# First two expert tiles begun inside the last attention period, with a new order of prologue, attention periods and last blending

### What is the reference?

```
qkv = x @ w_qkv                               # 128 -> 3 x 128
q_proj = elu1(q @ proj)  ; k_proj = elu1(k @ proj)      # elu1(x) = x + 1 where x > 0, else exp(x)
kv = sum over rows of k_proj * v ; k_sum = sum over rows of k_proj
attn = (q_proj @ kv) / (q_proj . k_sum + 1e-8)
x = layernorm(x + attn @ w_out + b_out)
scores = l2norm(x @ Wp.T) @ l2norm(sim).T / temperature
top 2 of 8 experts, softmax over the two scores
y_e = gelu(x @ W1[e] + b1[e]) @ W2[e] + b2[e]           # 128 -> 512 -> 128
x = layernorm(x + p1 * y_e1 + p2 * y_e2)
```

### What does the change do?

The kernel's arithmetic stays as it is. Its order changes in four places.

- Prologue: TensorE first multiplies a tile of zeros (that DVE writes) six times and, after the transposes of `w_qkv`, twice more; the four and six transposes of the identity that stood at the start and behind `values(0)` go. `values(0)` moves behind the first pair of key products; on DVE the low parts of the folded weights come ahead of the small work on `sim`.
- Periods: on TensorE `values`, the transposes of the key-value sums and the first key product of period s + 1 stand at the end of period s, ahead of `transpose_x2`; the second key product comes ahead of `gate`, and `rank` behind the first pair of query products. On DVE `top_two` stands behind the first key features and the first half of the heads, and the masked key-value sums ahead of `norm_rows`. On ACT `take_sums` precedes `take_x2`.
- Expert stage: the first two tiles are transposed, and the first one's `up` is done, within period 7. The four groups of heads of the last sequence stand together in round 2, third and fourth first. The tables of what is hung into the rounds move by one to three rounds. The rings grow to 20 and 16 tiles.
- End: the blending of sequence 6 begins at round 73 rather than 71.

```diff
-    XR = 16
-    YR = 12
+    XR = 20
+    YR = 16
...
-    PE_TAIL = {0: "gate6_num", 1: "num", 2: "attnT", 3: "rank6_mix", 6: "x2T", 7: "gate7", 10: "rank7"}
+    PE_TAIL = {4: "attnT", 5: "rank6_mix", 8: "x2T", 9: "gate7", 12: "rank7"}
...
-    Y_EARLY = 5
+    Y_EARLY = 4
-    C_AT = {0: 47, 1: 51, 2: 55, 3: 59, 4: 63, 5: 67, 6: 71}
+    C_AT = {0: 47, 1: 51, 2: 55, 3: 59, 4: 63, 5: 67, 6: 73}
...
             def keep_warm(n, bank):
                 for _ in range(n):
-                    nc.tensor.transpose(bank[:, 0:P], ident[:, :], ident[:, :])
+                    nc.tensor.matmul(bank[:, 0:P], squares[:, 0, :], squares[:, 0, :], start=True, stop=True)
...
+            pe.wait_ge(s_warm, 1)
+            keep_warm(6, B[0])
             pe.wait_ge(s_const, 10)
-            keep_warm(4, B[0])
...
-            values(0)
-            keep_warm(6, B[0])
             pe.wait_ge(s_fold_lo, 1)
-            for i in range(2):
-                for j in range(2):
-                    keys(0, i, j)
+            keys(0, 0, 0)
+            keys(0, 0, 1)
+            values(0)
+            keys(0, 1, 0)
+            keys(0, 1, 1)
...
                 sum_keys_values(s, 1)
+                if s + 1 == SEQS:
+                    up(0)
+                    transpose_tile(1)
+                if s + 1 < SEQS:
+                    values(s + 1)
+                transpose_sums(s)
+                if s + 1 < SEQS:
+                    keys(s + 1, 0, 0)
                 transpose_x2(r)
...
+                if i == 2:
+                    gate(SEQS - 2, 0)
+                    gate(SEQS - 2, 1)
+                    for t in (2, 3, 0, 1):
+                        numerators(SEQS - 1, t)
...
                 if q >= 0:
                     guard_norms(q)
-                    top_two(q)
                 normalize_heads(r, 0)
                 features(s, 0)
+                if q >= 0:
+                    top_two(q)
                 normalize_heads(r, 1)
...
+                if s == SEQS - 1:
+                    take_tile(0)
+                    take_w1(0)
+                mask_key_values(s)
                 norm_rows(r)
-                mask_key_values(s)
+                if s == SEQS - 1:
+                    take_tile(1)
+                    take_w1(1)
                 features(s, 3)
```

More of the change, by code:

```diff
@@ L338, in _ @@
                 load_tile(i)
-            for i in range(NT + 14):
+            for i in range(NT + 16):
                 if i == PADS_AT:
@@ L620, in rank, with transpose_tile, up, down @@
                 mm.then_inc(s_rank, 1)
+            def transpose_tile(i):
+                pe.wait_ge(s_xt[i % XR], 16 * (i // XR) + 16)
+                if i == 0:
+                    pe.wait_ge(s_relu, 4 * (SEQS - 1) + 3)
+                wait_if(pe, s_tT_sb, i)
+                nc.tensor.transpose(B[2][:, 0:P], xt[:, i % XR, 0:D], ident[:, :]).then_inc(s_tT, 1)
+            def up(i):
+                pe.wait_ge(s_w1_t, i + 1)
+                pe.wait_ge(s_tT_sb, i + 1)
+                wait_if(pe, s_gelu, i - 1)
+                if i == 0:
+                    pe.wait_ge(s_relu, 4 * SEQS)
+                for c in range(CH):
+                    mm = nc.tensor.matmul(B[i % 2][:, cols(c)], w1_t[:, i % WR, cols(c)], xtT[:, i % 2, :],
+                                          start=True, stop=True)
+                mm.then_inc(s_up, 1)
+            def down(i):
+                wait_listed(pe, i)
+                tab, j = listed(i)
+                offset = pe.value_load(tab[j:j + 1, 0:1], min_val=0, max_val=(E - 1) * F)
+                pe.wait_ge(s_gelu, i + 1)
+                wait_if(pe, s_y, i - 1)
+                if i == 0:
+                    pe.wait_ge(s_in_w2, 16)
+                if i == 0:
+                    pe.wait_ge(s_kv_bd, SEQS)
+                if i == 1:
+                    pe.wait_ge(s_attn, 2 * SEQS - 1)
+                for c in range(CH):
+                    rows = w2_sb[:, c * D:]
+                    mm = nc.tensor.matmul(B[3 + i % 2][:, 0:D], h[:, i % 2, cols(c)], rows[:, bass.ds(offset, D)],
+                                          start=(c == 0), stop=(c == CH - 1))
+                mm.then_inc(s_down, 1)
             def keep_warm(n, bank):
                 for _ in range(n):
-                    nc.tensor.transpose(bank[:, 0:P], ident[:, :], ident[:, :])
+                    nc.tensor.matmul(bank[:, 0:P], squares[:, 0, :], squares[:, 0, :], start=True, stop=True)
+            pe.wait_ge(s_warm, 1)
+            keep_warm(6, B[0])
             pe.wait_ge(s_const, 10)
-            keep_warm(4, B[0])
             pe.wait_ge(s_in_qkv, 32)
@@ L658, in _, with fold_gate @@
             sum_keys_values(0, 1)
-            pe.wait_ge(s_cols, 1)
-            nc.tensor.matmul(B[7][:, 0:E], wp_raw[:, :], simT[:, :], start=True, stop=True).then_inc(s_gfold, 1)
+            def fold_gate():
+                pe.wait_ge(s_cols, 1)
+                nc.tensor.matmul(B[7][:, 0:E], wp_raw[:, :], simT[:, :], start=True, stop=True).then_inc(s_gfold, 1)
+            values(1)
+            transpose_sums(0)
+            keys(1, 0, 0)
             for s in range(1, SEQS):
                 r, q = s - 1, s - 2
-                values(s)
-                transpose_sums(r)
-                if s == 1:
-                    pe.wait_ge(s_gw, 2)
+                pe.wait_ge(s_kv_bd, s)
+                keys(s, 0, 1)
                 if q >= 0:
+                    if s == 2:
+                        pe.wait_ge(s_gw, 2)
                     gate(q, 0)
                     gate(q, 1)
-                keys(s, 0, 0)
+                else:
+                    fold_gate()
+                    pe.wait_ge(s_gw, 1)
                 numerators(r, 0)
-                keys(s, 0, 1)
                 numerators(r, 1)
@@ L689, in _ @@
                 queries(s, 1, 1)
+                if s == SEQS - 1:
+                    transpose_tile(0)
                 sum_keys_values(s, 1)
[L691 to L706 removed]
@@ L820, in _ @@
             exps(0, 1)
+            exps(0, 2)
+            take_x(1)
+            exps(0, 3)
             act.wait_ge(s_cols_ps, 1)
@@ L1142, in _ @@
             x_low(1)
-            features(0, 3)
             dve.wait_ge(s_kv_mask, 1)
             mask_key_values(0)
+            features(0, 3)
             for s in range(1, SEQS):
```

140 lines of the change are left out of this document (53 added, 87 removed).

### What did one profiled run look like?

How to read it: one execution, slowest core, us unless ns; L and a number is a source line. 1 busy time by engine, 2 the same in 40 slices (tenths; PEclk the granted TensorE clock), 3 DMA queues, 4 the chain that set the end, 5 groups by cost and what they waited for, 6 DMA issues and landing times.

```text
span 326.2 us, 8830 instructions
## 1 busy us (share of the span) xinstructions
PE 287.1 (88%) x2550; PEld 256.0 (78%) x2550; DVE 214.1 (66%) x820; ACT 191.9 (59%) x511; POOL 173.4 (53%) x201
## 2 busy tenths in 40 slices
PE   5989899898989989897998999999999999999700
PEld 3768597776859677684887989999999999999700
DVE  1464768587785878867457576545545478888861
ACT  4475657565565656556335746565665566788842
POOL 2300215646476464657617567777765556677740
PEclk9999999999999999999879999999999999999955
DMA  5990101002121000340101123243330444554240
GB/s 153 335 262 4 34 3 58 27 26 60 33 66 34 27 28 29 93 98 27 42 2 41 53 76 101 79 121 94 108 102 34 142 129 134 161 177 149 88 162 32
DMA packets 23552, 27.92 MB, mean 86 GB/s; under 512 B 4248, under 2 KB 16580, under 8 KB 23506
## 3 DMA queue, kind: packets, MB, share of 16 engines
q1 hardware_dynamic: 19186, 18.82, 20.2%
q0 software_dynamic: 4320, 8.53, 7.4%
HBM read 16.17 MB, written 11.62 MB: 85 GB/s over the span
## 4 chain that ended last, share of the span: by engine, by line
PE 46%; issue 19%; POOL 16%; DVE 7%; DMA 5%; ACT 2%; DVEq 1%; POOLq 1%; SPq 1%; ACTq 0%
PE pair L704 16%; POOL routed_rows L381 10%; PE pair L724 8%; PE bank L724 8%; POOL rs L362 4%; PE bank L563 3%; PE pair L696 2%; POOL inv_norm L366 2%; DMA expert_rows<-y_sb,xt 1%; PE pair L494 1%; PE bank L636 1%; DMA x_tok<-in_L_attn_x_dram 1%; PE bank L606 1%; PE pair L496 1%; PE pair L495 1%
## 5 line engine op out<-in xcount | busy, mean ns | idle before, releaser
L856 ACT ACTIVATE h<-pair,w_t 128x128 f32<-128x128 f32 x284 | 81.2, 369 | 58.3 <-PE pair L704 58.3
L381 POOL DMA_INDIRECT routed_rows<-x,slot_of x64 | 65.1, 1018 | 56.1 <-issue 49.4
L404 POOL DMA_INDIRECT expert_rows<-y_sb,xt x71 | 71.9, 1013 | 36.3 <-DVE y_sb L1197 22.3
L704 PE MATMUL pair<-xtT,w_t 128*128 128x128 f32 x568 | 77.5, 280 | 1.2 <-DVE w_t L1188 1.2
L704 PEld LDWEIGHTS pair<-xtT,w_t 128*128 128x128 f32 x568 | 70.6, 196 | 2.0 <-DVE w_t L1188 1.8
L775 ACT ACTIVATE expo<-pair 128x1024 f32<-128x1024 f32 x32 | 32.8, 1026 | 33.5 <-PE pair L496 33.5
L1188 DVE COPY w_t<-w_sb 128x516 f32 x71 | 32.9, 463 | 24.7 <-issue 24.3
L724 PE MATMUL pair<-w_sb,h 128*128 x288 | 38.8, 279 | 0.4 <-ACT h L856 0.4
L724 PE MATMUL bank<-w_sb,h 128*128 x280 | 37.0, 275 | 0.0
L724 PEld LDWEIGHTS pair<-w_sb,h 128*128 128x128 f32 x288 | 35.8, 196 | 0.6 <-issue 0.6
L563 PEld LDWEIGHTS bank<-kv_bd,q_feat 128*128 128x128 f32 x256 | 32.9, 191 | 2.7 <-issue 0.3
(11 more groups left out here) (186 smaller groups left out, 472.9 us busy)
## 6 DMA issues: line engine op xcount, KB each, us to landing
xt<-routed_rows SPq DMA_DIRECT2D x71, 66.0 KB, 1.9
yb<-expert_rows SPq DMA_DIRECT2D x7, 512.0 KB
x_tok<-in_L_attn_x_dram SPq DMA_DIRECT2D x8, 256.0 KB, 3.0
w_sb<-in_L_ffn_W_dram SPq DMA_DIRECT2D x1, 2048.0 KB, 9.5
out_dram<-z SPq DMA_DIRECT2D x7, 256.0 KB, 2.1
expert_rows<-y_sb,xt POOLq DMA_INDIRECT x71, 2.3
routed_rows<-x,slot_of POOLq DMA_INDIRECT x64, 2.4
routed_rows<-pad_rows SPq DMA_DIRECT2D x8, 66.0 KB
```

Of the source, the lines that this page charges most:

```text
L381: pool.indirect_dma_start(out=xs_dram, out_offset=bass.IndirectOffsetOnAxis(ap=slot_of[:, s, t, k:k + 1], axis=0), in_=x2[:, s * T + t, :] ...
L404: pool.indirect_dma_start(out=y_dram, out_offset=bass.IndirectOffsetOnAxis(ap=xt_u[:, i % XR, D:D + 1], axis=0), in_=y_sb[:, i % YR, :], i ...
L704: mm = nc.tensor.matmul(B[i % 2][:, cols(c)], w1_t[:, i % WR, cols(c)], xtT[:, i % 2, :], start=True, stop=True)
L856: ins = nc.scalar.activation(h[:, i % 2, cols(c)], B[i % 2][:, cols(c)], ACT.Gelu, bias=w1_t[:, i % WR, F + c:F + c + 1])
```

### How long did it take before?

| | us |
|---|---|
| median of three runs | 329.66 (327.44 to 330.8) |
| profiled execution | 328.07 |
| its span, first to last instruction | 326.2 |
| TensorE busy, matmuls / weight loads | 287.1 / 256.0 |
| DVE / ACT / POOL busy | 214.1 / 191.9 / 173.4 |

### What happened to the run time?

The kernel now needs 4.8% less time.

The changed kernel takes **313.36 us** (median of four runs, 312.71 to 315.15), against 329.83 for the kernel before in the same runs: a ratio of 0.952 with a 95% interval of 0.9455 to 0.9584. Its profiled execution took 312.71 us with a span of 311.0, so the spans differ by 326.2 - 311.0 = 15.2 us. In the runs further down the ratios leave out single executions far above the rest of their kernel, which the medians count (318.15 us without the zero products, 500.79 us with the small rings).

A forecast was written before the change was run, and what follows sets the result against it. It took full TensorE rounds, a four-engine loop making TensorE wait for x2, and idle time plus a lowered clock as bounds. 2.2 + 6.0 + 7.4 - 0.6 = 15.0 off the 329.66 median gave 314.7 us, range 310 to 321.

The forecast's parts named there:

- Prologue: Start of the kernel: key products directly behind the fold, first exps at 11.95 rather than 13.27; 2.2 us saved, bounds 0.5 and 3.0.
- the rival of the early clock: Prologue: zero products raise TensorE's clock before the fold, whose 3.4 us become 1.7; time 313.0, chance 0.14.
- Periods: Attention periods: earlier exps, no wait at the scores, period 18.1 us; 1.05 saved in each of five, 0.8 in the last, 6.0 together.
- The cover that was named: Periods: masked sums (0.42) fit DVE's wait for POOL's root; values, sums and key product fill the time before x2.
- Expert stage: 155 to 210 us: 9.1 lost to idle and clock, minus 3.0 that stays, plus 1.3 moved into period 7; 7.4 saved.
- the idle time that was to stay: Expert stage: five rounds where DVE has other work beside its tiles, 0.6 us wait for `w_t` each; 3.0 us.
- the prediction's own test: Tail is wrong if weight loads are busy under 93% between the end of period 7 and the twentieth round.
- Rings: Expert stage: larger rings cover POOL's later fifth result; without them tile 20 would wait for result 4; costed at nothing.
- End: After the rounds: sequence 6's blending, begun two rounds later, ends about 0.85 later; 0.6 us lost, bounds nothing and 1.5.
- The new wait for heads: Periods: rival, TensorE waits for the heads as long as it did for x2; 6.0 lost, 320.7 us, chance 0.17.
- A second fall of the clock: Expert stage: rival, clock falls again around the last heads' sixteen small products; costs 2.9, time 317.6, chance 0.22.
- POOL did not become the bound: Periods: rival, POOL bounds the loop, each us beyond 1.0 of room lengthens every period; slower than before, 329.7 us, chance 0.04.

The follow-up runs named there:

- the last run: Changed kernel with first weights copied ahead of rows for tiles 1 and 6 alone, and sequence 6's blending at round 71: 312.01 us, ratio 0.948.
- the run with the early root: Changed kernel with POOL taking the root of the inverse norms before waiting for the first-choice rows to land: 315.85 us, ratio 0.956.
- the run with transposes: Changed kernel with sixteen transposes behind the constants instead of the zero products: 316.27 us, ratio 0.960.

### Why was the prediction right, point by point?

The forecast was 15.0 us off the profiled execution; 15.36 came off (328.07 - 312.71). The sum holds better than its terms: two came out 1.2 and 1.0 larger, one 1.9 smaller, and that they cancel is luck.

**Prologue, 2.2 forecast, 3.43 measured.** The order was right: keys directly behind the fold, low part waited for (0.96 idle at 8.84). Wrong was the fold: the zero products did not delay it to 6.3, and it ran in 1.92 rather than 3.4. That is the rival of the early clock. But the run without that work has its fold in 3.00 and loses 0.3 only; what the term undervalued was the order. There the fold starts at 5.81, and the first key products run at full pace (0.50 for the matmul at 9.13, as at 8.84 above), where the forecast had half speed for the first: first exps at 10.83 instead of 11.95. The measured 3.43 lies above the term's bound of 3.0. The cover ahead of the first transposes took all 1.44 of the earlier trace rows, not 0.9.

**Periods, 6.0 forecast, 6.96 measured** (5 x 1.18 from 36.87 to 126.64, and 1.06 in the last). Every step of the chain shows: squares alone ahead of the exps (+3.13; forecast +3.4), no wait at the scores, `place` at +9.08 (forecast +9.5), x2 without a wait. The wait for the heads is 0.26, where 0.6 was forecast; by the prediction's own working, 17.5 + 0.26 = 17.8, TensorE now sets the period. The cover that was named is real: by the difference of the ratios, times 329.8, the masked sums' old place loses 5.5 us, the old place of the transposes of x2 8.1, the top two ahead of the heads 12.3. These add to more than the whole gain: each alone leaves a wait through which the whole period goes, and the last two hold falls of the clock as well.

**Expert stage, 7.4 forecast, 5.49 measured.** This is the term that was mis-sized. The place was right: no clock below 1.00 from 25 to 293, and the transposition that opens the twenty-first round at 193.74, 49.09 behind the last transposes of x2 in a period instead of 55.03. That is 5.94 gained; 0.45 is lost again in the rounds behind it. The step that failed is the idle time that was to stay: 3.0, five times a wait of 0.6 that the earlier trace rows have for the matmuls, was taken off 6.15 of idle that was read from the weight loads. In those 49.09 us the loads are busy 44.91:

```profile
144.65:193.74 49.09, 46.99 (x406) 44.91 (x405) 32.05 (x148) 26.91 (x103) 29.96 (x32) 1.00 0.18 54
```

So 4.18 of idle stays in the loads' column and not 3.0, and the loads' own waits in that stretch name 3.9 of it:

```profile
PEld pair L638 <- DVE w_t L1101: 2.5, 4, 1.1
PEld bank L586 <- issue: 0.8, 1, 0.8
PEld pair L627 <- issue: 0.6, 2, 0.4
```

The matmuls' waits there, 1.70 for `w_t` and 0.25 for the rows, are smaller, as is their idle time: 46.99 + 1.95 = 48.94. Either column closes against its own waits. With what stayed taken from the same column as the idle time before, the prediction's sum gives 6.15 + 2.9 - 4.18 + 1.3 = 6.2 by the loads and 3.75 + 2.9 - 2.10 + 1.3 = 5.9 by the matmuls, both near the 5.94 up to that round. The Trainium skill (Perfetto Trace Analysis, "Identifying the Most-Contended Engine") prefers the loads; this stretch does not decide between the two, it speaks against mixing them. By the prediction's own test (loads under 93%: 44.91 / 49.09 = 0.915) the term was to be called wrong, and it was. One of the three waits for `w_t` comes from the change itself:

```profile
143.35 1.13 PE L638 MATMUL pair<-xtT,w_t 128*128 128x128 f32 x8 [1.00 <-ACT relu L801]
...
146.23 1.16 PE L638 MATMUL pair<-xtT,w_t 128*128 128x128 f32 x8 [0.87 <-DVE w_t L1101]
```

The first products of both tiles wait, 1.00 within the period and 0.87 behind it, which the prediction did not cost.

**Rings, nothing forecast, nothing measured, and some 14 lost without them.** The cover was named and the stall put at tile 20, where it came. What it is worth was not: most of the change's gain hangs on two numbers that cost nothing.

**End, 0.6 lost forecast, 0.69 measured.** The mechanism shows in the rows that answer to the earlier trace rows: the last sequence waits no longer for its transfer but for the blending of sequence 6 (its shift, `nm`, at 299.75).

```profile
299.75 0.16 DVE L1270 SCALAR_TENSOR_TENSOR nm<-mv,rs 128x4 f32<-128x4 f32 x1 [1.12 <-POOL rs L371]
299.83 0.61 DVE L1244 SCALAR_TENSOR_TENSOR z<-yb,probs,x 128x128 f32<-128x128 f32 x2
```

With the blending two rounds earlier the end is 17.5 again (17.6 in the last run).

**Rivals.** The new wait for heads is 1.7 us in six periods, not 6.0 in sum. A second fall of the clock behind the heads did not come in the profiled execution. It did come in the run with the transposes of x2 first, and the three other executions of the changed kernel have a mean granted clock of 0.968 to 0.970 against 0.976; whether and where theirs fell is not on record. That the clock held where the term needed it is in part luck. POOL did not become the bound; it did in the run with the early root.

### What carries over to other kernels?

A wait that returns every period went here because pieces were taken out of the loop and put where the rest of the wait was; with either place undone a wait came back, 9.4 us for x2 in one run and 7.4 for the heads in another. When work moves earlier, follow each queue that has not moved with it: here the rings' depth decided over some 14 us (0.042 of the ratio), because one engine's scatters and one queue's pad writes stood where they were. And when a term is built on idle time, take what is saved and what stays from the same engine's column, and check it against that engine's own waits (busy + waits = stretch).

### What did the runs show of the hardware?

**Transposes raise the clock.** Weight loads take 190 to 192 ns right behind 22 transposes and nothing else, 333 to 337 behind the six of the run without such work and behind the ten of the kernel before. The Trainium skill (TensorE: Matmul & The Clock Gate, "Part 4: PE-mode transpose") would have kept the lower level there; the measurement decides.

**A late landing of scattered rows costs a period up to 2.6 us.** POOL waits for the first-choice rows to land before it takes the inverse norms. In most periods that wait is 1.4 to 1.5, in some 1.8 to 3.0. It is not all chance: in the changed kernel and all ten runs that keep this order on POOL the fourth of the six waits is 2.04 to 2.50, where the kernel before has 1.38. In the run with transposes:

```profile
111.29 0.13 POOL L397 IOTA x<- 128x4 int32 x1 [2.34 <-DMA routed_rows<-x,slot_of]
...
114.48 2.14 POOL L367 TENSOR_TENSOR inv_norm<-norm_c,minus_half 128x4 f32<-128x4 f32 x1
114.51 1.24 DVE L939 SCALAR_TENSOR_TENSOR k_feat<-expo,relu 128x1024 f32<-128x1024 f32 x1
116.66 0.26 DVE L1003 TENSOR_TENSOR scores<-bank,inv_norm 128x16 f32<-128x16 f32 x2 [0.91 <-POOL inv_norm L367]
...
119.56 0.66 PE L570 MATMUL bank<-ident,attn 128*128 128x128 f32 x4 [0.67 <-DVE attn L966]
```

And the clock behind that (columns as in the stretches of the profile after):

```profile
122.00:124.00 2.00, 2.00 (x10) 1.90 (x10) 1.19 (x4) 1.05 (x2) 1.39 (x3) 0.50 0.37 86
```

The root begins 0.03 ahead of DVE's feature product and takes 2.14 instead of 1.05: it ends 0.87 after that product's end. In two other runs it began 0.16 and 0.62 after such a product's start and ended 0.90 and 0.91 after its end. In the changed kernel one began 0.08 ahead and took its 1.05. So POOL is held up until DVE's product is nearly done, unless it is a little ahead. The Trainium skill (SBUF — State Buffer, "🔬 SBUF: two separate sides") tells of a port pair that the two share and that the one which starts first holds for its whole instruction. The roots that began 0.16 and 0.62 late agree; the one that began 0.03 ahead does not, and the feature product took its 1.22 to 1.26 in all four cases, also where the root was first. The scores then come 0.91 late, TensorE idles 0.46 and 0.67, and the clock stands at 0.50 from 122 to 124: 20.48 instead of 17.9. The run without zero products had the same lateness (0.51 and 0.67 idle) and no fall of the clock, and lost 1.1. What makes a landing late was not found; it is likely, but not shown, that much of the spread between executions (312.71 to 315.15) is such periods.
